# Linear attention: the mean over heads is summed on TensorE, turned, in two column tiles, with the key laid out twice

**Profile.** How to read it: one execution, slowest core, us unless ns; L and a number is a source line. 1 busy time by engine, 2 the same in 40 slices (tenths; PEclk the granted TensorE clock), 3 DMA queues, 4 the chain that set the end, 5 groups by cost and what they waited for, 6 DMA issues and landing times. The chain is left out here.

```text
span 1036.9 us, 22896 instructions
## 1 busy us (share of the span) xinstructions
PE 878.5 (85%) x7703; PEld 656.1 (63%) x7704; DVE 553.9 (53%) x1405; ACT 392.3 (38%) x1108; POOL 265.7 (26%) x422
## 2 busy tenths in 40 slices
PE   3888855999999733999999499999995699999985
PEld 1444424777777633999999367777773356666663
DVE  2999972555555431343433245545541467777762
ACT  0444430544444410222121033334331366677752
POOL 1666641000000342000000211111102345444421
PEclk9999975999999655999999789999996799999996
DMA  5795003000000011111112400000000000000000
GB/s 171 247 402 193 15 21 102 9 14 8 8 11 1 1 36 66 36 36 35 35 35 66 142 16 12 17 10 10 5 1 16 5 9 12 19 20 18 14 11 31
DMA packets 37873, 49.78 MB, mean 48 GB/s; under 512 B 4853, under 2 KB 32405, under 8 KB 37689
## 3 DMA queue, kind: packets, MB, share of 16 engines
q1 hardware_dynamic: 34312, 40.07, 11.4%
q0 software_dynamic: 2640, 7.21, 2.1%
q10 hardware_dynamic: 864, 1.76, 0.5%
HBM read 36.69 MB, written 12.34 MB: 47 GB/s over the span
## 5 line engine op out<-in xcount | busy, mean ns | idle before, releaser
L763 DVE TENSOR_REDUCE a_smax<-a_p_s 128x4 f32<-128x512 f32 x128 | 81.9, 682 | 55.4 <-PE a_p_s L874 55.4
L771 DVE TENSOR_SCALAR a_q_t<-a_p_q,constants,a_q_bias 128x128 f32<-128x128 f32 x128 | 43.7, 404 | 101.3 <-PE a_p_q L828 101.3
L701 ACT ACTIVATE a_prob<-a_p_s 128x512 f32<-128x512 f32 x128 | 66.1, 602 | 69.0 <-PE a_p_s L937 69.0
L1266 PEld LDWEIGHTS e_p_h<-e_xs_t,e_w_now 128*128 128x128 f32 x736 | 88.0, 196 | 2.0 <-issue 0.9
L1266 PE MATMUL e_p_h<-e_xs_t,e_w_now 128*128 128x128 f32 x736 | 88.2, 279 | 0.5 <-ACT e_xs_t L1183 0.5
L1252 PE MATMUL e_p_y<-w,e_hidden_t 128*128 x368 | 83.2, 379 | 0.0
L170 POOL TENSOR_SCALAR a_rstd<-a_mv 128x1 f32<-128x1 f32 x32 | 6.1, 191 | 274.3 <-DVE a_mv L786 274.3
L1252 PEld LDWEIGHTS e_p_y<-w,e_hidden_t 128*128 128x128 f32 x368 | 68.1, 190 | 8.6
L1188 ACT ACTIVATE e_hidden_t<-e_p_h,e_b_now 128x128 f32<-128x128 f32 x92 | 26.3, 369 | 112.3 <-PE e_p_h L1266 112.3
L1204 DVE TENSOR_SCALAR e_hidden_t<-e_p_h,e_b_now 128x128 f32<-128x128 f32 x92 | 25.9, 345 | 74.1 <-PE e_p_h L1266 74.1
L525 PE MATMUL l_p_q<-l_wq,l_xn_t 128*128 128x512 f32 x128 | 62.4, 611 | 0.0
(11 more groups left out here) (260 smaller groups left out, 2006.3 us busy)
## 6 DMA issues: line engine op xcount, KB each, us to landing
w<-in_w_w SPq DMA_DIRECT2D x16, 1024.0 KB, 12.4
tokens_by_expert<-l_zero SPq DMA_DIRECT2D x23, 128.0 KB, 3.2
e_xs<-tokens_by_expert SPq DMA_DIRECT2D x23, 128.0 KB, 2.0
experts_output<-e_y POOLq DMA_DIRECT2D x23, 128.0 KB, 2.0
x<-in_x_seq SPq DMA_DIRECT2D x4, 512.0 KB, 5.3
x_by_sequence<-x SPq DMA_DIRECT2D x16, 128.0 KB, 1.7
x<-x_by_sequence SPq DMA_DIRECT2D x4, 512.0 KB, 6.1
out<-p_result SPq DMA_DIRECT2D x16, 128.0 KB, 1.7
```

What stands on the lines that cost most here:

```text
L701: nc.scalar.activation(prob[:, i, :], p_s[i][:], ACT.Exp).then_inc(exp_ready, 1)
L763: nc.vector.tensor_reduce(smax[:, i, 0:4], halves(p_s[i][:]), AX.X, ALU.max).then_inc(max_ready, 1)
L771: t = nc.vector.tensor_scalar(q_t[:, half, parity], p_q[:, half * P:(half + 1) * P], k.const("parity")[:, parity:parity + 1], q_bias[:, ha ...
L1266: t = nc.tensor.matmul(o, w1_now[:, s, i, j * P:(j + 1) * P], xs_t[:, i, :], start=i == 0, stop=i == KD - 1)
```

**Starting point.**

- time, median of 3 runs: 1033.2 us (1028.18 to 1038.04)
- the profiled execution: own time, span: 1038.58 us, 1036.9 us
- busy over the span: PE, PEld: 878.5 us (85%), 656.1 us (63%)
- busy over the span: DVE, ACT, POOL: 553.9 us (53%), 392.3 us (38%), 265.7 us (26%)
- mean granted TensorE clock: 0.915 of full speed

**Computes.**

```python
q = (x @ Wq.T + bq).reshape(T, B, H, K)          # H = 16 heads, K = 64
k = layer_norm(x @ Wk.T + bk, k_gamma, k_beta)
v = layer_norm(x @ Wv.T + bv, v_gamma, v_beta)
outer = jnp.einsum('tbk,tbd->tbkd', k, v)
s = jnp.cumsum(outer, axis=0)
scaling = jax.lax.rsqrt(jnp.arange(1, T + 1, dtype=x.dtype))
s = s * scaling[:, None, None, None]
qn = jnp.mean(jax.nn.softmax(q, axis=-1), axis=2)   # mean over the heads
attn = jnp.einsum('tbk,tbkd->tbd', qn, s)
```

**Change tried.** The sum over heads leaves VectorE. TensorE multiplies each head's 64 columns of `qprob` by the identity, which turns them, and adds the heads up in PSUM: even heads into partitions 0 to 63 of `p_qkt`, odd heads into partitions 64 to 127, two column tiles of 64 in turn. That is 16 matmuls of 128 rows x 64 weight columns, with 128 moving columns. The two halves are never added to each other; instead the key is written twice side by side, turned in one transpose to 128 partitions, and `gram` contracts over 128 partitions in place of 64 and zeros. The key's gain and shift are laid out twice as well. `qprob` is now released by TensorE's transposes (`qkt_ready`), not by VectorE's sum.

```diff
-        qk = sb("qk", [P, 2, 2 * QK])
+        qk = sb("qk", [P, 2, 3 * QK])
...
 # GpSimd
-            nc.gpsimd.memset(qk_t[QK:P], 0.0).then_inc(zeroed, 1)
+            nc.gpsimd.memset(qk_t[:], 0.0).then_inc(zeroed, 1)
...
-                    after(pool, qmean_ready, n)
+                    after(pool, qkt_ready, n)
...
 # ScalarE
-                    key, value = qk[:, s, QK:2 * QK], v[:, s, :]
+                    key, value = qk[:, s, 2 * QK:3 * QK], v[:, s, :]
...
-                    nc.scalar.activation(key, key, ACT.Copy, scale=kvr[:, 0:1]).then_inc(kn_ready, 1)
+                    nc.scalar.activation(qk[:, s, 0:2 * QK].rearrange("p (a b) -> p a b", b=QK),
+                                         key.unsqueeze(1).to_broadcast([P, 2, QK]), ACT.Copy,
+                                         scale=kvr[:, 0:1]).then_inc(kn_ready, 1)
...
-                    nc.scalar.copy(qk_t[0:QK, 0, :], p_qkt[0:QK, 0:P])
-                    nc.scalar.activation(qk_t[0:QK, 1, :], p_qkt[0:QK, P:2 * P], ACT.Identity, bias=k.col("kb", rows=QK),
-                                         scale=k.col("kg", rows=QK)).then_inc(qkt_copied, 1)
+                    nc.scalar.copy(qk_t[:, 0, :], p_qkt[:, 0:P])
+                    nc.scalar.activation(qk_t[:, 1, :], p_qkt[:, P:2 * P], ACT.Identity, bias=k.col("kb"),
+                                         scale=k.col("kg")).then_inc(qkt_copied, 1)
...
 # VectorE
-                if st.has(3):
-                    n, s = st.n(3), st.slot(3)
-                    dve.wait_ge(prob_ready, n + 1)
-
-                    nc.vector.tensor_reduce(qk[:, s, 0:QK], qprob[:].rearrange("p (h k) -> p k h", k=QK), AX.X,
-                                            ALU.add).then_inc(qmean_ready, 1)
...
 # TensorE
-                    pe.wait_ge(qmean_ready, n + 1)
                     after(pe, qkt_copied, n)
                     hold(pe, kn_ready, n + 1)
-                    for c in range(2):
-                        t = nc.tensor.transpose(p_qkt[0:QK, c * P:(c + 1) * P], qk[:, s, c * QK:(c + 1) * QK],
-                                                k.const("ident"))
+                    nc.tensor.transpose(p_qkt[:, P:2 * P], qk[:, s, 0:2 * QK], k.const("ident"))
+                    hold(pe, prob_ready, n + 1)
+                    for h in range(QH):
+                        at = h % 2 * QK
+                        t = nc.tensor.matmul(p_qkt[at:at + QK, 0:P], qprob[:, h * QK:(h + 1) * QK], k.const("ident"),
+                                             start=h < 2, stop=h >= QH - 2, skip_group_check=True)
                     t.then_inc(qkt_ready, 1)
```

More of the change, by code:

```diff
@@ L280, in linear_attention @@
         max_ready, sub_ready, exp_ready = sem("max_ready"), sem("sub_ready"), sem("exp_ready")
-        sum_ready, rsum_ready, prob_ready, qmean_ready = (
-            sem("sum_ready"), sem("rsum_ready"), sem("prob_ready"), sem("qmean_ready"))
+        sum_ready, rsum_ready, prob_ready = (
+            sem("sum_ready"), sem("rsum_ready"), sem("prob_ready"))
         less_mean_ready, kv_centred, kv_ln, kn_ready, vn_ready, vgain_ready, v_ready = (
@@ L1839, in lay_out @@
     f, p = "L1_ffn_", "L1_xattn_"
-    vectors = {"kg": a[l0 + "k_gamma"], "kb": a[l0 + "k_beta"], "xg": a[p + "ln_x_g"], "xb": a[p + "ln_x_b"],
+    vectors = {"kg": np.concatenate([a[l0 + "k_gamma"]] * 2), "kb": np.concatenate([a[l0 + "k_beta"]] * 2), "xg": a[p + "ln_x_g"], "xb": a[p + "ln_x_b"],
                "lg": a[p + "ln_l_g"], "lb": a[p + "ln_l_b"],
```

**Outcome.** New time over old: 1.0078, so slower.

The changed kernel takes 1042.45 us (median of 10 executions, 1039.79 to 1050.49), where the kernel before took 1036.51 us in the same comparison (10 executions, 1028.18 to 1038.04). The ratio is 1.0078, with a 95% interval of 1.0047 to 1.0109: about 8 us slower (5 to 11 by the interval), so within 1% by the ratio, with the upper end of the interval just beyond. It is not the quotient of the two medians, which lie 5.9 us apart (1.0057).

The account below looks back on a forecast made before the run. It took TensorE to bound the linear attention after the change: a step of 7.9 - 1.2 + 1.9 = 8.6 us at most, about 0.6 us more, over some 13 full steps +8 us, so 1041 us, range 1033 to 1050.

Parts of the forecast that it names:

- That TensorE becomes the limit: Linear attention: VectorE, relieved of 1.92 us, has some 6 us of work a step; TensorE then sets the step.
- The price of the matmuls: TensorE in the linear attention: 32 instructions at 0.06 us each, overlapping in two column tiles, cost about 1.9 us.
- The forecast's bad case: Linear attention: column tiles do not overlap, 32 instructions cost 3.7 us, time about 1065 us; held unlikely, no number given.
- What the step gives back: TensorE's step in the linear attention: wait, transpose time and mask lateness removed, 1.2 us taken off 7.9 us.
- 0.93 us of wait for the sum: TensorE's idle time before the two transposes, released by VectorE's sum over heads; claimed to go, 0.93 us a step.
- 0.1 us of transpose: TensorE's step: one short transpose replaced by the matmuls, claimed to save about 0.1 us.
- 0.15 us of a late mask: TensorE's wait before the output for the masked gram, 0.39 us: perhaps 0.15 us of lateness goes, a short wait stays.
- About 0.6 us more a step, 13 times, so 8 us: Linear attention: TensorE's step grows about 0.6 us, in some 13 full steps, for +8 us.
- That fill and drain stay equal: Linear attention outside the full steps: the matmuls only take the place of the sum, of equal length.
- That nothing behind the stage changes: Kernel after the linear attention: claimed unchanged; clock at 1.00 before, TensorE only busier after.
- That VectorE set the pace before: Linear attention before the change: VectorE sets the pace, busy 9.83 of 10 us, against TensorE's 8.72.
- The way to "not slower": Linear attention: mask wait also goes, fill and drain shorten; step about 8.0 us, time 1034 us; no separate chance.

**Why the prediction was right.**

The cause, outright: the change moved the limit of the linear attention's steps from VectorE to TensorE, and to a higher one. The 32 short matmul instructions of a tile cost TensorE 1.90 us in a step, of which idle time and waits paid some 1.3 us; the step, from one output matmul to the next, went from 7.91 to 8.53 us on the mean of twelve, the stage's last output came 8.26 us later, and the kernel went from a median of 1036.51 to 1042.45 us (ratio 1.0078, 1.0047 to 1.0109). With 16 of the 32 instructions left out the step fell to 7.66 us, by exactly the 0.87 us that they take; and with VectorE's old sum done as well, unused, the step stayed at 8.53 us.

- **That TensorE becomes the limit: right.** VectorE was busy 9.83 of 10 us before and TensorE 8.72. After, TensorE's only wait in a step read from its timeline is 0.17 us, and 18 us of extra VectorE work in 80 us changed nothing.
- **The price of the matmuls, forecast 0.06 us an instruction and 1.9 us a tile from another stage that uses the same shape in alternating column tiles: right.** It was 1.90 us. The forecast rested on the overlap of neighbours in different tiles, and that is the reason: with the same matmuls grouped, eight in one tile and then eight in the other, they took 3.26 us, the step 9.89 us, and the kernel 1066.7 us. The forecast's bad case, had the tiles not overlapped, was 3.7 us a tile and 1065 us. The Trainium skill, TensorE: Matmul & The Clock Gate, Part 3: Packing small matmuls, says that matmuls on different tiles of the array run concurrently; by that rule, the traces agree for column tiles of 64, at 0.054 us an instruction against 0.10 us in one tile.
- **What the step gives back, forecast as 0.93 us of wait for the sum, 0.1 us of transpose and 0.15 us of a late mask, 1.2 us in all: near, with each term off.** It was about 1.3 us on the mean of the steps (1.90 - 0.62). In one step, measured from start to start, 1.09 us went with the wait behind the q projection, 0.02 us with the transposes and 0.28 us before the output. The transposes gave nothing because the wide one, with what follows it, takes 0.20 us where the two narrow ones took 0.22.
- **About 0.6 us more a step, 13 times, so 8 us: right in size, in part by luck.** The mean was 0.62 us, and the last output starts 8.26 us later. But the forecast's own terms, 1.9 - 1.2, give 0.7 us a step and 9 us in all; the 0.6 came from rounding, and the real step gave back the 0.1 us more that makes it true. The time of 1041 us stood on a time before of 1033.2 us, where the comparison had 1036.51: the rise of 8 us agrees with the ratio, and is 2 us above the difference of the medians, 5.9 us.
- **That fill and drain stay equal, because the matmuls take the place of a sum of the same length: wrong, by little.** The last three steps took 20.53 us before and 21.77 us after, 1.2 us more (7.31, 7.59 and 5.63 us one by one against 8.49, 6.35 and 6.93; the last one alone is 1.3 us more), and the first output came 0.5 us earlier. Ahead of the last tile TensorE waits 2.46, 0.69 and 1.12 us, the last time for the softmax; its granted clock, 1.00 until 156 us, is 0.50 from 157.30 to 160.20 us, and the last 32 instructions took 3.41 us from first start to last end, against 1.97 us in a full step. VectorE's sum took 1.87 us in the same place, at a clock of 0.50 of TensorE, and 1.92 us in a full step: it did not grow longer at half of that clock, and the matmuls did.
- **That nothing behind the stage changes: right for the code, not for the time.** In the profiled pair 7 of the 8.26 us came back behind the stage, where the granted clock happened to be higher after (0.86 against 0.74 from 780 to 840 us, for one). Over all executions, by the ratio of 1.0078, about 8 us stay.
- **That VectorE set the pace before: right, but less than it sounds.** With its 1.92 us sum left out and nothing in its place the step was 7.30 us and the kernel took 1023.54 us, 1.1% less by its ratio of 0.9891. Only 0.61 us a step comes back; then the exponential, held up behind GpSimd and the normalisation of the values, delays the mask, as its timeline shows. From that kernel the matmuls cost 1.23 us a step (8.53 - 7.30). On this evidence, even if they had been free, the change would have given about 11 us (7 to 16 by the interval of that ratio).
- **The way to "not slower", a step of 8.0 us with the mask's wait gone: it did not come, and would not have been enough.** The wait shrank from 0.39 to between 0.17 and 0.25 us and did not go, since `gram`, mask and output follow one another on two engines; without it the step would still be about 8.3 us (8.53 less 0.17 to 0.25).

The row of the last tile's matmuls in the timeline of the changed kernel, the busy times and the clock of that stretch there (the clock is the third number from the end), and the last sum in the timeline of the kernel before:

```profile
157.27 3.41 PE L555 MATMUL l_p_qkt<-constants,l_qprob 128*64 128x128 f32 x32 [1.12 <-POOL l_qprob L371]
```

```profile
157.30:160.20 2.90, 2.90 (x28) 2.90 (x30) 0.00 (x0) 0.00 (x0) 0.00 (x0) 0.50 0.13 45
```

```profile
149.51 1.87 DVE L493 TENSOR_REDUCE l_qk<-l_qprob 128x64 f32<-128x1024 f32 x1 [1.18 <-POOL l_qprob L371]
```

**What to carry to other kernels.**

When work moves from the busiest engine to the second busiest, add it to the receiver's step from start to start, take off only the waits that the move removes, and compare with the step of today: 1.9 us went onto an engine with about 1.3 us to spare in a step. What the giver gains counts only down to the next chain, which a kernel with the work left out altogether shows (7.30 us here, not 7.91 - 1.92). A price per instruction can be read from another stage of the same kernel if the shape and the order of the tiles are the same, and it should be read from starts.

**What the runs showed of the hardware that was not expected.**

- The order of the matmuls alone was worth 1.36 us a step and 2.4% of the kernel (1.0315 against 1.0078): alternating between two column tiles of 64, 32 instructions with 128 moving columns took 1.90 us; grouped by tile, 3.26 us, at equal durations of each (137 ns a load, 273 ns a matmul).
- The reason can be read from single starts: in alternating order the two matmuls of a pair start 5 to 7 ns apart and the next pair 109 ns later; grouped, nearly each starts 109 ns after the one before, which is also what a full-width instruction of `gram` takes (109 to 112 ns). Two tiles did the work in the time of one.
- Weight loads run beside matmuls on the same rows, in either order. The Trainium skill, TensorE: Matmul & The Clock Gate, Part 3: Packing small matmuls, ties the overlap of loads and matmuls in flight to different row groups. Here the grouped instructions, all on the same 128 rows and eight matmuls at a time in the same tile, take 109 ns each with a load of 137 ns to every one, and in the q projection most of the full-width loads, of 190 ns, start within 2 ns of the start of a matmul of 0.59 us on the same rows; the measurement decides.
- The block of matmuls has a fixed part: 16 instructions took 1.03 us and 32 took 1.90 us, so 0.054 us each and 0.16 us besides. In the single starts it lies at the two ends: 160 ns in place of 109 from the first pair to the second, and 205 ns from the last start to the next matmul of full width. The grouped order has the same 160 and 205 ns. No run here shows what the engine does in them.
- The same code behind the stage took 7 us less in one profiled execution than in the other: the stage lost 8.26 us and the executions differ by 1.2 us, at mean granted clocks of 0.915 before and 0.931 after. A single pair of times would have hidden most of this change.
